# Pacing indirect scatters and gathers by TensorE's progress in two mixture-of-experts layers

## The diff under test

In `moe0` each scatter of groups 2 and 3 waits for a number of TensorE's units. In `moe1` the bursts are cut into groups of four, each behind one unit: scatter 0 over the shared units, scatters 1 to 3 and gathers 0 to 2 over the routed units at fixed places. The combining of pairs moves later, and four pairs are combined at the very end. The stores of the output move accordingly.

```diff
@@ moe0, gpsimd
-                for n in (2, 3):
-                    for j in range(2 * RT):
-                        route_scatter(pool, n, j)
+                for j in range(2 * RT):
+                    if j:
+                        pool.wait_ge(h_done, (j * 7 + 7) // 8)
+                    route_scatter(pool, 2, j)
+                for j in range(2 * RT):
+                    pool.wait_ge(h_done, 2 * FT + max(0, (j - 6) // 2))
+                    route_scatter(pool, 3, j)
@@ moe1
-        PAIR_AT = {20: 0, 21: 1, 23: 2, 25: 3, 33: 4, 34: 5, 36: 6, 38: 7, 43: 8, 44: 9, 46: 10, 47: 11}
+        PER_GROUP = 4
+        PACED = (("scatter", 1, 0), ("scatter", 2, 10), ("scatter", 3, 19), ("gather", 0, 27), ("gather", 1, 35), ("gather", 2, 43))
+        PAIR_AT = {30: 0, 32: 1, 34: 2, 36: 3, 38: 4, 40: 5, 42: 6, 44: 7, 46: 8, 48: 9}
@@ moe1, sync
-                    if l == 38:
+                    if l == 44:
                         finish(0)
-                    if l == 50:
+                    if l == 52:
                         finish(1)
@@ moe1, gpsimd
-                def scatter(b):
-                    pool.wait_ge(rows_ready, b + 1)
-                    pool.wait_ge(x_lo, 2 * (b + 1))
-                    for t in range(RT):
-                        for k in range(K1):
+                def scatter(b, first, end):
+                    if first == 0:
+                        pool.wait_ge(rows_ready, b + 1)
+                        pool.wait_ge(x_lo, 2 * (b + 1))
+                    for j in range(first, end):
+                        t, k = j // K1, j % K1
...
-                def gather(b):
+                def gather(b, first, end):
...
-                scatter(0)
-                scatter(1)
-                scatter(2)
-                pool.wait_ge(x_lo, 2 * RG)
-                pool.wait_ge(lg_done, RG)
-                gather(0)
-                scatter(3)
-                gather(1)
-                gather(2)
-                gather(3)
+                OPS = RT * K1
+                for q in range(U0):
+                    pool.wait_ge(h_done, H0 + q)
+                    scatter(0, q * 4, q * 4 + 4)
+                for r in range(NR):
+                    pool.wait_ge(h_done, H0 + U0 + r)
+                    for what, b, begin in PACED:
+                        first, end = (r - begin) * PER_GROUP, (r - begin + 1) * PER_GROUP
+                        if 0 <= first < OPS:
+                            what_of = scatter if what == "scatter" else gather
+                            what_of(b, first, min(end, OPS))
+                gather(2, 20, OPS)
+                gather(3, 0, OPS)
@@ moe1, vector
                 for j in (5, 6, 7):
                     products_of_job(j)
                     add_job(j - 1)
                     lowers_of_job(j)
-                    combine(7 + j)
+                    if j < 7:
+                        combine(5 + j)
                 add_job(7)
-                combine(15)
+                for pair in range(12, 16):
+                    combine(pair)
```

More of the change, by code:

```diff
@@ L1686, in gather @@
-                def gather(b):
-                    for u in range(YB):
-                        pool.wait_ge(y_sent[u], 16 * (b + 1) * GROUPS // YB)
-                    for t in range(RT):
+                def scatter(b, first, end):
[4 more added lines that the diff above has]
+                        t, k = j // K1, j % K1
+                        pool.indirect_dma_start(
+                            routed[b], bass.IndirectOffsetOnAxis(ap=rows[:, b * RT + t, k:k + 1], axis=0),
+                            xhl[:, b, t, :, :].rearrange("p s d -> p (s d)"), None,
+                            bounds_check=ROWS - 1, oob_is_err=False).then_inc(sent[b], 16)
@@ L1690, in gather @@
+                def gather(b, first, end):
+                    if b == 0 and first == 0:
+                        pool.wait_ge(x_lo, 2 * RG)
+                        pool.wait_ge(lg_done, RG)
+                    if first == 0:
+                        for u in range(YB):
+                            pool.wait_ge(y_sent[u], 16 * (b + 1) * GROUPS // YB)
+                    for j in range(first, end):
+                        t, k = j // K1, j % K1
                         nt = b * RT + t
-                        if nt >= GB:
+                        if nt >= GB and k == 0:
@@ L1692, in gather @@
                             pool.wait_ge(used, 2 * K1 * ((nt - GB) // 2 + 1))
[L1693 to L1696, removed]
+                        pool.indirect_dma_start(
+                            yb[:, nt % GB, k, :], None, eo[b],
+                            bass.IndirectOffsetOnAxis(ap=rows[:, nt, k:k + 1], axis=0)).then_inc(got[nt % GB], 16)
```

## The program it belongs to

```python
# sublayer 2: 8 experts of width 896, top 2, capacity 80 per sequence and expert
dispatch = jnp.einsum('bsm,bsec->ebcm', hidden_states, dispatch_mask)
h1 = jnp.einsum('ebcm,emh->ebch', dispatch, w1)
h3 = jnp.einsum('ebcm,emh->ebch', dispatch, w3)
expert_out = jnp.einsum('ebch,ehm->ebcm', jax.nn.silu(h1) * h3, w2)
final = jnp.einsum('ebcm,bsec->bsm', expert_out, combine_mask)
...
# sublayer 4: 16 experts of width 128, top 4 within the 2 best of 4 groups, and a shared expert
tidx, tw = _route(x, router_weight, e_bias)
g = jnp.einsum('th,eih->tei', x, gate_w)
u = jnp.einsum('th,eih->tei', x, up_w)
h = jax.nn.silu(g) * u
yo = jnp.einsum('tei,ehi->teh', h, down_w)
combine = jnp.zeros((T, E), tw.dtype).at[jnp.arange(T)[:, None], tidx].add(tw)
routed = jnp.einsum('te,teh->th', combine, yo)
shared = _mlp(hidden_states.reshape(-1, H), sh_gate_w, sh_up_w, sh_down_w)
return (routed + shared).reshape(orig_shape)
```

## Where the time went without the edit

| what | before |
|---|---|
| median of 3 runs (lowest to highest) | 1949.12 us (1947.78 to 1958.76) |
| profiled execution, its span | 1950.8 us, 1949.0 us |
| PE, DVE, ACT, POOL busy | 83%, 61%, 47%, 39% |
| routed products of the last layer, first to last start | 1559.8 to 1874.8 us |
| transposing load of the last layer on the queue of SP | median 1.28 us, four a unit; a store of results 0.6 us |
| VectorE waiting for gathered rows from 1560 us on | 24.1 us in 5 waits, the longest 13.7 us |
| GpSimd's issue of one scatter or gather | 1.0 us, one each 1.28 to 1.31 us in a burst |
| last gathers (batch 3), first to last | 1897 to 1938 us |

### Profiler output for the unedited kernel

How to read it: one execution, slowest core, us unless ns; L and a number is a source line. 1 busy time by engine, 2 the same in 40 slices (tenths; PEclk the granted TensorE clock), 3 DMA queues, 4 the chain that set the end, 5 groups by cost and what they waited for, 6 DMA issues and landing times. The chain is left out here.

```text
span 1949.0 us, 42333 instructions
## 1 busy us (share of the span) xinstructions
PE 1619.5 (83%) x16024; PEld 1214.6 (62%) x16024; DVE 1184.5 (61%) x2641; ACT 921.5 (47%) x1607; POOL 758.0 (39%) x926
## 2 busy tenths in 40 slices
PE   4699999758999999999992799999954798787883
PEld 3356656437788888888882466666533476565651
DVE  4688788635465555555544878887623755745454
ACT  3478777633444444444431465566433255333330
POOL 2156557857210101010006544432213736576426
PEclk9699999868999999999996899999975899988896
DMA  9853333114635545544213444432205579999984
GB/s 288 201 119 68 64 64 74 45 34 149 218 128 176 185 131 157 192 160 126 60 47 96 96 91 83 89 59 57 43 5 195 149 175 233 227 261 263 214 209 127
DMA packets 394204, 261.08 MB, mean 134 GB/s; under 512 B 319135, under 2 KB 366667, under 8 KB 392728
## 3 DMA queue, kind: packets, MB, share of 16 engines
q1 hardware_dynamic: 367768, 173.06, 36.6%
q0 software_dynamic: 26240, 85.32, 14.5%
HBM read 77.81 MB, written 107.74 MB: 95 GB/s over the span
## 5 line engine op out<-in xcount | busy, mean ns | idle before, releaser
L1379 PE MATMUL ps<-m_xT,m_w_halves 128*128 128x256 f16 x3360 | 414.7, 274 | 6.4 <-DMA m_xT<-dispatched 4.4
L1379 PEld LDWEIGHTS ps<-m_xT,m_w_halves 128*128 128x128 f16 x3360 | 329.8, 98 | 45.9 <-DMA m_xT<-dispatched 4.7
L948 ACT ACTIVATE a_probs<-ps 128x1024 f32<-128x1024 f32 (+1 forms) x256 | 234.6, 916 | 176.8 <-PE ps L793 175.7
L1396 PE MATMUL ps<-m_w_halves,m_hiddenT 128*128 128x256 f16 x1680 | 229.7, 273 | 8.0 <-DVE m_hiddenT L1490 8.0
L1057 POOL TENSOR_TENSOR a_probs<-a_probs,a_half_above 128x512 f32<-128x512 f32 x128 | 162.0, 1269 | 158.2 <-ACT a_probs L948 157.8
L1357 POOL DMA_DIRECT2D expert_out<-m_y x40 | 28.7, 718 | 482.8 <-DVE m_y L1466 482.8
L1448 ACT ACTIVATE m_hiddenT<-m_hidden 128x256 f16<-128x256 f32 x280 | 116.6, 416 | 185.5 <-DVE m_hidden L1487 185.5
L1490 DVE TENSOR_TENSOR m_hiddenT<-m_hidden,m_hiddenT 128x256 f16<-128x256 f32 x280 | 119.0, 425 | 134.9 <-ACT m_hiddenT L1448 134.9
L1814 PE MATMUL ps<-m_w_halves,m_rowsT 128*128 x1152 | 154.0, 285 | 44.0 <-DMA m_rowsT<-routed 43.6
L1129 DVE TENSOR_REDUCE a_qT<-ps 128x4 f16<-128x1024 f32 x128 | 156.6, 1223 | 50.4 <-PE ps L804 49.6
L1396 PEld LDWEIGHTS ps<-m_w_halves,m_hiddenT 128*128 128x128 f16 x1680 | 162.9, 98 | 32.9 <-DVE m_hiddenT L1490 14.0
(11 more groups left out here) (272 smaller groups left out, 2820.9 us busy)
## 6 DMA issues: line engine op xcount, KB each, us to landing
routed<-m_zeros POOLq DMA_DIRECT2D x32, 768.0 KB, 4.3
routed_out<-m_y SPq DMA_DIRECT2D x48, 512.0 KB
r_w_load<-in_L_w SPq DMA_DIRECT2D x24, 896.0 KB
dispatched<-r_xT SPq DMA_DIRECT2D x10, 1024.0 KB, 6.8
expert_out<-m_y POOLq DMA_DIRECT2D x40, 256.0 KB, 2.6
a_ctx_in<-in_ctx SPq DMA_DIRECT2D x32, 256.0 KB, 3.0
m_experts_load<-in_L_experts SPq DMA_DIRECT2D x18, 384.0 KB, 3.5
experts_f<-m_experts_halves SPq DMA_DIRECT2D x18, 384.0 KB, 2.8
```

What stands on the lines that cost most here:

```text
L948: A(pr[:, g % 2, 2 * jp:2 * jp + 2, :], SC[:, :, 0:SPAN], ACT.Exp, scale=1.0 / math.sqrt(DH)).then_inc(asem["ex"], 1)
L1379: last = mm(psum[:, v % HB, m * CH:(m + 1) * CH], wh[:, u, ws_, m, d_ * F0 + f_ * P:d_ * F0 + (f_ + 1) * P], xT[:, q % XB, xs_ * KT + d_, ...
L1396: last = mm(psum[:, 4 + 2 * (q % 2) + t, 0:D], hT[:, hs_, f_, t * P:(t + 1) * P], wh[:, u, ws_, 2, f_ * D:(f_ + 1) * D], start=f_ == 0 and ...
```

## A guess before measuring

TensorE was taken to set the first expert layer's time, with scatters and gathers slowing the last layer's routed loop. The sum was 1949 + 11 + 11 - 9 = 1962, predicted as 1960 us, range 1938 to 1980.

## On the chip

Run time went up by 1.4%.

The changed kernel takes 1981.86 us (median of 9 runs, 1972.41 to 2237.97) beside 1952.33 us of the kernel before (10 runs, 1947.78 to 1960.91). The ratio is 1.0137, 95% interval 1.0115 to 1.0159: some 27 us slower (0.0137 of 1952; the medians lie 30 us apart). One execution of 2237.97 us, at a mean granted clock of 0.71, is left out of the ratio. The profiled execution of the changed kernel is its fastest, with a span of 1970.2 us against 1949.0 us before. So the two traces differ by 21 us and not by 27: 13.6 us more in the first expert layer, 15.3 us more in the last, and 8 us less in the stages ahead of and between them, which the change does not touch.

What follows compares the result with a forecast made beforehand.

Steps and rivals of the forecast that it cites:

- the fourth chunk (chunk 3) begins near 508: First expert layer: group 3's sixteen scatters wait until about 479, the last leaves at about 500; adds 11 us nothing later can hide.
- the first routed unit about 11 us late: Last layer: batch 0's last four scatters wait for seven shared units, about 1552; routed products start about 1570, not 1560; adds 11 us.
- VectorE's wait for gathered rows goes, minus 9 us: Last layer: VectorE's wait for gathered rows, 13.7 us at its longest, goes; subtracts 9 us.
- Scatters and gathers slow TensorE from 8.6 to 6.1 matmuls per us, and spreading them does not make them free: Routed loop, last layer: it holds about as many scatters and gathers after as before (180 against 176), so spreading frees nothing.
- The 32 gathers behind the last store stay: End of the last layer: the 32 gathers of 1.3 us behind the last store remain; counted as 0.

## Afterwards

### Why the range just held and the middle was too low

The forecast was 1960 us, or 11 us more than the 1949 us of the kernel before; the kernel became 1.37% slower, some 27 us. On that base this is 1976 us, 4 us below the range's top of 1980; the later median of 1981.86 us, beside 1952.33, lies above it. The outcome, slower by over 1%, had been given 0.31, and 0.62 had gone to a change within 1%.

The main cause: the last scatters of a group were tied to TensorE's progress so late that the loads which need the whole group, and with them TensorE, had to wait. It happens twice: in the first expert layer, where a chunk of rows needs the 16 scatters of its group, and in the last layer, where the first routed units need the 32 scatters of batch 0. With the pacing of the first expert layer alone, the kernel before took 1.0084 times as long; with the pacing of batch 0's scatters in the last layer alone, 1.0072. The two add up to 1.0156, and the changed kernel has 1.0137 (1.0115 to 1.0159). With both taken back and everything else of the change left in, the ratio was 0.9998 (0.9972 to 1.0024). The prediction had both delays, at 11 us each where they are some 14, and took off 9 us that were not there.

- **First expert layer: the fourth chunk (chunk 3) begins near 508, plus 11 us.** Right in place and mechanism, a little small. It began at 507.2, but the layer had started 4.2 us earlier in that execution, so the loss at this point is 13.5 us, and 13.6 over the whole layer (580.3 against 566.7 us from first to last hidden product). The step had the last scatter, the one that chunk 3 needs, leave at about 500; on the same clock it left at 502.5. A first part is that TensorE, whose units the scatters wait for, took 6.52 us over its first 36 matmuls, where the kernel before took 5.36:

```profile
450.93 5.36 PE L1379 MATMUL ps<-m_xT,m_w_halves 128*128 128x256 f16 x36 [2.04 <-DVE m_w_halves L1458]
```

  The other is the price of 1.28 us a scatter. The last sixteen took 22.1 us and not 20.5, as one of them took 2.61 us instead of 0.97; the kernel before has such ones too (2.13 and 2.29 us in the same stretch). The step had all of these sixteen wait for the same fourteen units; the last eight wait for one to four more, but the trace shows no idle time for it. It also missed that TensorE now waits 7.0 us for chunk 2, where it had not waited. That adds nothing, because chunk 3 waits for GpSimd's last scatter whenever TensorE gets there. Nor do the slow matmuls behind that wait. Behind it TensorE took 2.74 us for twelve matmuls at a granted clock of 0.52, and 1.47 us for the next twelve. The Trainium skill ("TensorE: Matmul & The Clock Gate", Part 1) has an idle TensorE start again at 1.2 GHz; the trace agrees, with 0.52 of full speed behind a wait of 7 us. GpSimd had no slack to give: issuing in one burst it finished its last scatter at 490.1, and TensorE already waited 4.4 us for it. The waits put 19.9 us of idle time between its scatters.

- **Last layer: the first routed unit about 11 us late.** Right mechanism, undersized: the effect is 14 us by both comparisons (1.0070 to 0.9998 when it was taken out, 1.0072 when it was put in alone). I had taken the start of the first routed products as the measure, and counted 5 us too many from the scatters to it: on the clock of the kernel before the last scatters went at 1552, as forecast, and the products began at 1565, not 1570. So the products start only 5 us later, counted from the layer's first instruction. But by then only the first unit is loaded and the second under way, where before the loads of three had been issued. What matters is the queue of loads, whose first load moves by 17 us (from 84 to 100 us behind the layer's start), and the queue sets the end. That 11 came near 14 is in part luck: the wrong measure and the long landing nearly cancel. The table shows the queue; all times are us behind the layer's first instruction, in one execution of each kernel.

| kernel | first routed load | last routed load | end |
|---|---|---|---|
| before | 84 | 407 | 492 |
| changed | 100 | 417 | 507 |
| changed, first expert layer put back | 101 | 421 | 511 |
| before, batch 0's scatters paced | 100 | 420 | 505 |
| changed, both pacings taken back | 83 | 407 | 498 |
| as the last, three quarters of 96 gathers left out | 82 | 406 | 494 |

  With both pacings taken back the layer's end is 3 to 6 us later than before in these single executions, behind loads that end when they did. The medians do not show it (0.9998, an interval of 5 us either way).

- **VectorE's wait for gathered rows goes, minus 9 us.** This is the step that failed. The wait did shrink. Kernel before, from 1560 us on (us in total, times, longest):

```profile
DVE x_res L2160 <- DMA m_gathered<-routed_out,m_routed_row: 24.1, 5, 13.7
```

  and the changed one:

```profile
DVE x_res L2173 <- DMA m_gathered<-routed_out,m_routed_row: 15.7, 3, 6.5
```

  But it gained nothing. The longest wait, 13.7 us, ended at 1909 us, behind the loop, where 32 gathers at 1.3 us each set the end and VectorE only follows them: from batch 3's first gather to the kernel's end it is 51.3 us before and 51.2 us after. Timeline of VectorE in the kernel before, the combine behind that wait:

```profile
1909.25 3.63 DVE L2160 SCALAR_TENSOR_TENSOR x_res<-m_gathered,m_gather_weight,x_res 128x256 f32<-128x256 f32 x8 [13.69 <-DMA m_gathered<-routed_out,m_routed_row]
```

  Inside the loop alone (the same kernel, the instructions on gathered rows from 1560 to 1890 us, idle time ahead of them and how often) it was 1.1 us:

```profile
  DMA m_gathered<-routed_out,m_routed_row: 1.1, 2
```

  So there was nothing to win. The total had been taken from a window that held the tail too.

- **Scatters and gathers slow TensorE from 8.6 to 6.1 matmuls per us, and spreading them does not make them free.** The result, no gain from spreading, came out, but not for that reason. I had compared an early with a late stretch of the loop. The early one holds 64 matmuls of the routing among its 484, without which its 8.6 per us is 7.5, and it starts with three units loaded ahead. With 72 gathers left out TensorE passed 395 matmuls in a 60 us stretch where it had passed 394, and the time stayed (0.9992 against 0.9998). The Trainium skill ("DMA: Bandwidth & Descriptors", Issuing engines are not separate DMA queues) says that DMAs of all issuing engines interleave on the same 16 DMA engines. The trace agrees that they share them, as the mean busy share of these engines falls from 1.14 to 0.77 without those gathers; but taking that load away won no time here, and a share above 1 was no sign of a bound.

- **The 32 gathers behind the last store stay.** Right: batch 3's first gather moved by 21.4 us, the span by 21.2.

- **What stays open.** The load queue takes 317 to 324 us from first to last routed load in every variant, where 48 units at the median prices (four loads of 1.28 us, a store of 0.6, the gaps between) make 283. The median hides most of the rest: over the 192 loads of the kernel before the mean is 1.46 us, 34 us more in all. Part of that is waiting for free buffers, 12 to 31 us in all by variant. With these waits taken off a load still takes 1.39 to 1.45 us on average, as some 50 of the 192 take over 1.4 us. Why these are slow was not tried; without three quarters of the gathers they are as many.

### What to carry to other kernels

When a burst is paced by a consumer's progress, write down for each of its last pieces two times: when the pace lets it go, and when the load that needs the whole group would otherwise have started. Pacing is free only while the first is the earlier. Here it was not: the last scatter of the first expert layer left 13 us later than in the burst, the first routed load of the last layer 17 us later, and the even spread of the rest won nothing (0.9998). Before counting a wait as a gain, cut the window at the end of the stage and ask which engine sets the time there: the 13.7 us that the gain was built on stood in a tail that GpSimd's 32 gathers set.

### What the runs showed of the hardware

A DMA share of 1.14 in a window of the last layer did not mean that the DMA engines were the limit: taking three quarters of the gathers away lowered it to 0.77 and moved the total by less than its interval (0.9992, 0.9968 to 1.0015). In a burst GpSimd issued one indirect DMA each 1.28 us (1.0 us busy and 0.3 us between), and a few took 2.1 to 2.7 us; the last 32 gathers took 41 us. Behind a wait of 7 to 8 us TensorE ran some 3 us at a granted clock of 0.52 to 0.53. The transposing loads took 1.28 us by the median and 1.46 us on average, waits for buffers included, so a queue priced by the median came out 34 us short over 192 loads.
